# Routing and norms reordered in a fused attention and expert kernel

**Trace summary.** One profiled execution on the slowest core, in us unless ns is written; L12 is line 12 of the kernel. 1 busy time (PEld: TensorE's weight loads), 2 busy tenths in 40 slices (PEclk: granted clock), 3 DMA queues, 4 the chain that ended last, 5 costly groups with the idle time before them and its releaser, 6 DMA issues.

```text
span 2187.7 us, 59387 instructions
## 1 busy us (share of the span) xinstructions
PE 1977.0 (90%) x17550; PEld 1877.8 (86%) x17550; DVE 1606.8 (73%) x5773; ACT 1188.7 (54%) x3994; POOL 1222.8 (56%) x2823
## 2 busy tenths in 40 slices
PE   3378999999999999999999999999997599999997
PEld 3367898999989899998989999899996499999997
DVE  3444888888888888888888888888876477777774
ACT  2343666566566656656665665666564255555553
POOL 0221666666666666666666666666656245555444
PEclk9686999999999999999999999999999699999999
DMA  9467444544454454444445544544453244444432
GB/s 201 85 193 202 127 124 118 135 123 114 116 135 117 118 136 125 114 115 132 121 118 132 130 112 115 132 122 118 128 132 83 57 76 75 74 74 74 74 48 25
DMA packets 306911, 248.89 MB, mean 114 GB/s; under 512 B 87010, under 2 KB 299585, under 8 KB 306801
## 3 DMA queue, kind: packets, MB, share of 16 engines
q1 hardware_dynamic: 249788, 217.03, 38.6%
q0 software_dynamic: 41984, 19.26, 6.7%
q10 hardware_dynamic: 15093, 12.03, 2.0%
HBM read 121.13 MB, written 108.18 MB: 105 GB/s over the span
## 4 chain that ended last, share of the span: by engine, by line
PE 33%; POOL 30%; issue 23%; DVE 5%; ACT 3%; DMA 3%; POOLq 2%; SPq 0%; ACTq 0%; DVEq 0%
PE bank L1609 29%; POOL slot_rows L783 8%; POOL probs_n L807 4%; POOL probs_n L806 3%; POOL tick L685 2%; PE bank L1774 2%; POOL rs L727 2%; ACT probs L994 2%; DMA bias_raw<-in_L_attn_b_qkv 1%; POOL x_norm L745 1%; PE bank L1907 1%; POOL x_norm L746 1%; POOL rms L753 1%; POOLq L479 1%; POOL out_rows L888 1%
## 5 line engine op out<-in xcount | busy, mean ns | idle before, releaser
L806 POOL TENSOR_TENSOR probs_n<-probs,row_inv 83x128 f32<-83x128 f32 x512 | 207.8, 406 | 245.3 <-DVE row_inv L1336 244.2
L994 ACT ACTIVATE probs<-bank,neg_max 83x165 f32<-83x165 f32 x512 | 197.9, 391 | 192.2 <-DVE neg_max L1331 189.5
L888 POOL DMA_INDIRECT out_rows<-y_out,token_i x128 | 205.6, 1607 | 86.6 <-issue 74.9
L783 POOL DMA_INDIRECT slot_rows<-z_row,slot_i x128 | 220.6, 1724 | 40.3 <-issue 37.3
L1609 PE MATMUL bank<-xt_h,wq_h 128*128 128x166 f32 x768 | 213.3, 278 | 2.0 <-DVE o_l L1352 2.0
L1609 PE MATMUL bank<-xt_l,wq_hb 128*128 128x166 f32 x768 | 213.4, 278 | 0.0
L1609 PE MATMUL bank<-xt_h,wq_l 128*128 128x166 f32 x768 | 213.2, 278 | 0.0
L1609 PE MATMUL bank<-xt_h,wq_hl 128*128 128x166 f32 x768 | 213.1, 278 | 0.0
L1774 PE MATMUL bank<-ident,probs_n 83*128 83x83 f32 x1024 | 142.5, 249 | 77.0 <-DVE pt_h L1343 54.3
L1609 PE MATMUL bank<-xt_l,wq_h 128*128 128x166 f32 x768 | 212.0, 276 | 0.0
L807 POOL TENSOR_TENSOR probs_n<-probs,row_inv 83x126 f32<-83x126 f32 x512 | 211.2, 413 | 0.0
(11 more groups left out here) (257 smaller groups left out, 8140.8 us busy)
## 6 DMA issues: line engine op xcount, KB each, us to landing
v_rows<-v_out SPq DMA_DIRECT2D x128, 288.0 KB, 2.6
v_rows<-v_out SPq DMA_DIRECT2D x128, 240.0 KB, 3.5
v_h<-v_rows SPq DMA_DIRECT2D x64, 384.0 KB
v_l<-v_rows SPq DMA_DIRECT2D x64, 384.0 KB
v_rest<-v_rows SPq DMA_DIRECT2D x192, 126.0 KB
q_h<-q_h SPq DMA_DIRECT2D x32, 330.0 KB, 3.5
slot_rows<-empty_row ACTq DMA_DIRECT2D x8, 1313.0 KB
zs_in<-slot_rows SPq DMA_DIRECT2D x32, 328.2 KB
```

The lines of the kernel that those rows point to most:

```text
L783: pool.indirect_dma_start(out=slot_rows, out_offset=bass.IndirectOffsetOnAxis(ap=slot_i[0:m, t, k:k + 1], axis=0), in_=z_row[0:m, t, :], i ...
L806: nc.gpsimd.tensor_tensor(probs_n[:, g % 2, t, 0:KEYS], main, inv.to_broadcast([T0, KEYS]), ALU.mult)
L888: pool.indirect_dma_start(out=out, out_offset=bass.IndirectOffsetOnAxis(ap=token_i[:, c, t:t + 1], axis=0), in_=y_out[:, c % 2, t, :], in_ ...
L994: nc.scalar.activation(probs[:, g % 3, t, 0:S], src[:, t, 0:S], ACT.Exp, bias=neg_max[:, g, t:t + 1], accum_out=row_sum[:, g, t:t + 1]).th ...
```

**Starting point.**

| what | value |
|---|---|
| median of 3 runs | 2187.55 us (2183.1 to 2193.69) |
| profiled execution | 2189.47 us, span 2187.7 us |
| TensorE / VectorE / ScalarE / GpSimd busy, of the span | 90% / 73% / 54% / 56% |
| TensorE busy, 0 to 200 us | 106.05 us, mean granted clock 0.82 |
| TensorE busy, 700 to 1100 us (turns) | 384.70 us, granted clock 1.00 |
| TensorE busy, 1600 to 1720 us (last turn, last routing) | 86.56 us, granted clock 0.89 |
| TensorE busy, 1720 to 2187 us (experts) | 438.13 us, granted clock 0.97 |

**Reference program.**

```python
h = concatenate([patches @ W + b + pos, txt])             # 32 x 165 x 192
q, k, v = split(layernorm(h) @ W_qkv + b_qkv)             # reshaped to 8 heads
h = h + (softmax(q @ k.T) / sqrt(192)) @ v @ W_proj + b_proj
z = layernorm(h)
p = softmax(z @ gate_w.T);  w, e = top_k(p, 2)            # weights divided by their sum
slot = position of the token in its expert's queue (cumulative count, capacity-limited)
buf[slot] = z
y = buf + (silu(g) * u) @ w2   with g, u = rmsnorm(2 * buf) * norm_w @ w13
h = h + sum over the 2 experts of w * y[slot]
```

**Modification.** Steps are counted as in the code, from 2 to 10. The polish of the second norm's scale on GpSimd goes behind head 3. Its application on VectorE goes to the end of step 4, the turning of z behind the value chunk of step 5. The squares for the row scale move from VectorE to ScalarE. x is turned behind head 0. The choice of the experts goes to steps 8 and 9. The counts come before the q chunks, value chunk 6 between the q and the k chunks. On GpSimd the ranks and the scatter come before the first norm of sequence i + 2. The last sequence has its own rows, `z_last`. The third part of each q and k chunk (the ends of two heads, 64 rows each) is emptied for two chunks at once, with columns of weights and bias put in another order for it (one more DMA for the bias); VectorE's `qk_low` follows the same pairs. Five of the eight clears of the slots are issued before the first x, the other three in steps 3, 5 and 7 of the first turn. The core of the diff (left out: the new order of the weight columns, the start-up's chunk order, the same order in the DMA queue, and places where only `z_row` becomes `z_of(b)`):

```diff
 KEYS = 128
+EARLY_CLEARS = 5
 REST = 42
...
-            return uses + y[1:]
+                uses += [v[s - 4]] if 4 <= s < 10 and leads else []
+                uses += routing[0:1] if s == 5 and follows else []
+            if not leads:
+                return uses + routing[2:] + y[1:]
+            return uses + (routing[2:] if follows else []) + q + v[6:7] + k + v[7:] + y[1:]
...
+        def z_of(b):
+
+            return z_last if isinstance(b, int) and b == LAST else z_row
...
+        def tail_banks(part, kind, n):
+
+
+            begin = {"before": 0, "first": uses.size("before")}.get(part, uses.size("before") + uses.size("first"))
+            first = (begin + uses.lists[part].index((kind, n - 1))) % GB
+            assert first + 1 < GB
+            return ring_banks[:, first:first + 2, 2 * SP:2 * SP + S].rearrange("p k s -> p s k")
...
-            def ln2_scale(b):
+            def ln2_start(b):
                 wait(ln2_stats, b + 1)
                 rs_start(1)
+
+            def ln2_polish():
                 rs_polish(1).then_inc(ln2_rs, 1)
 
             def normed(g, i):
                 normed(1, i)
                 normed(2, i)
                 if follows:
-                    ln2_scale(i - 1)
+                    ln2_start(i - 1)
                 normed(3, i)
+                if follows:
+                    ln2_polish()
                 normed(4, i)
                 residual(i)
                 normed(5, i)
                 normed(7, i)
                 if follows:
                     rms_scale(i - 1)
+                if follows:
+                    rank(i - 1)
+                    if part == "last":
+                        ln2_start(i)
+                        ln2_polish()
+                    scatter(i - 1)
                 if two_follow:
                     ln1_start(i + 2)
                     step(rs_polish(0), carry=True)
                     for t in range(2):
                         ln1_apply(t)
-                if follows:
-                    rank(i - 1)
-                    scatter(i - 1)
...
             def qk_high(i, part, kind, n):
                 src = use(part, i, (kind, n))
-                src = src[:, 0:3 * SP].rearrange("p (k s) -> p k s", k=3)
+                src = src[:, 0:2 * SP].rearrange("p (k s) -> p s k", k=2)
                 main, pair = (q_h[:, 0, :], q_h[:, 1, :]) if kind == "q" else (k_h, k_hl)
-                r = pair[:, 0:ROWS].rearrange("p (s j) -> p j s", j=HEADS)
-                pairs = main[:, 0:ROWS].rearrange("p (s j) -> p s j", j=HEADS)
-                nc.scalar.copy(pairs[:, :, 2 * n:2 * n + 2], src[:, 0:2, 0:S].rearrange("p k s -> p s k"))
-                nc.scalar.copy(r[0:64, 2 * n, :], src[0:64, 2, 0:S])
-                nc.scalar.copy(r[0:64, 2 * n + 1, :], src[64:128, 2, 0:S]).then_inc(ring_act, 1)
+                by_token = lambda t: t[:, 0:ROWS].rearrange("p (s j) -> p s j", j=HEADS)
+                last = nc.scalar.copy(by_token(main)[:, :, 2 * n:2 * n + 2], src[:, 0:S, :])
+                if n % 2:
+                    a.wait_ge(main_low, (0 if part == "before" else i * 4 + 4) + 2 * (kind == "k") + n // 2 + 1)
+                    ends = tail_banks(part, kind, n)
+                    for half in range(2):
+                        js = slice(2 * (n - 1) + 2 * half, 2 * (n - 1) + 2 * half + 2)
+                        last = nc.scalar.copy(by_token(pair)[0:64, :, js], ends[64 * half:64 * half + 64])
+                last.then_inc(ring_act, 1)
...
+            def squares(b):
+                a.wait_ge(z_ready, b + 1)
+                for t in range(2):
+                    nc.scalar.activation(square[:, t, :], z_of(b)[:, t, 0:D], ACT.Square,
+                                         accum_out=rms[:, 0, t:t + 1]).then_inc(z_squares, 1)
...
                 exps(i, 0)
                 exps(i, 1)
                 for s in STEPS:
-                    if part == "first" and s - 2 < E:
-                        clear_slots(s - 2)
-                    if part == "first" and s == HEADS + 2:
+                    if part == "first" and s in (3, 5, 7):
+                        clear_slots(EARLY_CLEARS + (s - 3) // 2)
+                    if part == "first" and s == 9:
                         clear_out()
-                    if s == 2 and leads:
-                        xt_high(i, part, i + 1)
                     if s < HEADS + 2:
                         probs_t_h(i, s - 2)
                     if s < HEADS:
                         exps(i, s)
+                    if s == 2 and leads:
+                        xt_high(i, part, i + 1)
                     if s == 7 and follows:
                         route_exps(i - 1)
                     if s >= 3:
                         o_high(i, part, s - 3)
+                    if 4 <= s < 10 and leads:
+                        v_evac(i, part, i + 1, s - 4)
                     if s == 5 and follows:
                         zt_evac(part, i, i - 1)
-                    if s >= 4 and leads:
-                        v_evac(i, part, i + 1, s - 4)
+                        squares(i - 1)
                 if leads:
-                    for kind in "qk":
-                        for n in range(4):
-                            qk_high(i, part, kind, n)
+                    for n in range(4):
+                        qk_high(i, part, "q", n)
+                    v_evac(i, part, i + 1, 6)
+                    for n in range(4):
+                        qk_high(i, part, "k", n)
                     v_evac(i, part, i + 1, 7)
...
+            a.wait_ge(h_loaded, 32)
+            for e in range(EARLY_CLEARS):
+                clear_slots(e)
             xt_high(0, "before", 0)
...
             turn(0, "first")
             with a.Fori(1, LAST) as i:
...
-                by_token = lambda t: t[:, 0:ROWS].rearrange("p (s j) -> p s j", j=HEADS)[:, :, js]
-                nc.vector.tensor_tensor(by_token(lm), src[:, 0:2, 0:S].rearrange("p k s -> p s k"), by_token(hm).bitcast(F32), ALU.subtract)
-                r = by_chunk(pair)
-                for k in range(2):
-                    j = 2 * n + k
-                    dst = by_chunk(q_l1)[0:64, j, :] if kind == "q" else r[64:128, j, :]
-                    last = nc.vector.tensor_tensor(dst, src[64 * k:64 * k + 64, 2, 0:S], r[0:64, j, :].bitcast(F32), ALU.subtract)
-                last.then_inc(ring_dve, 1)
+                last = nc.vector.tensor_tensor(by_token(lm)[:, :, js], src[:, 0:S, :], by_token(hm)[:, :, js].bitcast(F32), ALU.subtract)
+                if n % 2 == 0:
+                    last.then_inc(main_low, 1)
+                else:
+                    ends = tail_banks(part, kind, n)
+                    for half in range(2):
+                        js = slice(2 * (n - 1) + 2 * half, 2 * (n - 1) + 2 * half + 2)
+                        dst = by_token(q_l1)[0:64, :, js] if kind == "q" else by_token(pair)[64:128, :, js]
+                        last = nc.vector.tensor_tensor(dst, ends[64 * half:64 * half + 64], by_token(pair)[0:64, :, js].bitcast(F32), ALU.subtract)
+                    last.then_inc(ring_dve, 2)
 
             def v_low(i, part, n):
...
 
             def route_slots(b):
                 v.wait_ge(slots_ranked, b + 1)
+                if z_of(b) is z_last:
+                    v.wait_ge(rows_scattered, 64 * LAST)
...
             def ln2_apply(i, earliest):
                 v.wait_ge(ln2_rs, i + 1)
-                if not earliest:
+                if not earliest and z_of(i) is z_row:
                     v.wait_ge(rows_scattered, i * 64)
                 for t in range(2):
-                    last = apply(z_row[:, t, 0:D], h_mid[:, t, :], 1, t)
+                    last = apply(z_of(i)[:, t, 0:D], h_mid[:, t, :], 1, t)
                 last.then_inc(z_ready, 1)
-
-            def ln2_squares(i):
...
                     if s == 2:
                         invs(i, 1)
-                    if s == 2 and leads:
-                        xt_low(i, part)
                     if s < HEADS + 2:
                         probs_t_l(i, s - 2)
                     if s < HEADS:
                         invs(i, s)
-                    if s == 4 and follows:
-                        ln2_apply(i - 1, isinstance(i, int) and i == 1)
+                    if s == 2 and leads:
+                        xt_low(i, part)
                     if follows:
-                        if s == 7:
+                        if s == 8:
                             choose_likelihood(i - 1)
-                        if s == 8:
                             choose_most(0)
+                        if s == 9:
                             choose_first(0)
-                        if s == 9:
                             choose_most(1)
-                        if s == 10:
                             choose_first(1)
-                            choose_weights()
+                            choose_weights(i - 1)
                     if s >= 3:
```

(102 more changed lines are left out.)

1 line of the change is left out of this document (removed).

**Effect.** The edit saved 1.1% of the run time.

The changed kernel takes 2164.92 us (median of 4 runs, 2162.45 to 2167.42) against 2187.97 us, a ratio of 0.989 with a 95% interval of 0.987 to 0.991: 23 us faster, where 45 us were forecast.

What follows compares the result with a forecast made beforehand. TensorE was taken to set the pace, busy 384.70 of 400 us in the repeated turn. 2187.5 - 30 (turns) - 7 (start) - 8 (end) = 2142 us; predicted 2143 us, range 2115 to 2176.

Steps and rivals of the forecast that it cites:

- 30, 8 and 7: Microseconds forecast as saved: 30 in 30 turns, 8 at the end, 7 in the start and first turn.
- the 0.37 us before head 3: TensorE's gap waiting on GpSimd each turn; with the polish behind head 3, all 0.37 us were to go.
- the 0.62 us before head 7: TensorE's gap waiting on VectorE each turn; with the likelihood off step 7's front, all 0.62 us were to go.
- x behind head 0: Four transposes fill head 1's 0.46 us gap, but head 0's gap grows by about as much: no net gain.
- Paired ends of q and k: The q and k ends take half as many operations, but the engines relieved had slack there; no size given.
- The start and the end: Start: 25 us won in the first turn, 18 paid back, 7 taken; end: z's own row buffer gives 8 us.
- The feared loss: Scatter ahead of GpSimd's first norm might delay next head 0: 2 us in each of 30 turns, about 2203 us.

Runs made afterwards that it cites:

- gate a step later: Changed kernel with the routing's gate product, logits and exponentials one step later (steps 7, 7 and 8): 2159.83 us, loop 1451.9 us.

**Why the prediction was right in direction and nearly twice too large.**

The time fell by 23 us between the medians. Between the profiled executions it fell by 26.7 us: 15.8 us in the 31 turns, 6.4 us at the end and 4.5 us at the start. The forecast was 45 us (30, 8 and 7). Most of the excess is in the turns.

**The main cause**, the largest of the parts that were undone singly and about a third of the gain: the likelihood of the routing (three operations that make probabilities of the experts' exponentials) no longer stands in front of the low half of the turned probabilities on VectorE. With it alone back at the front of step 7 the kernel took 2173.1 us, 8.2 us more (6.4 us in the loop), and its fastest execution, 2170.2 us, is slower than any of the changed kernel. VectorE's timeline ahead of head 7, before (the first of the three operations, L1286, and the end of the low half, L1343, that TensorE waits for):

```profile
1002.52 0.17 DVE L1286 TENSOR_REDUCE r<-rt 83x2 f32<-83x16 f32 x1
1004.52 0.37 DVE L1343 SCALAR_TENSOR_TENSOR pt_h<-pt_h,low_rows,bank 128x166 fp32r<-128x166 f32 x1
```

and after (the same two are L1333 and L1392):

```profile
1036.75 0.25 DVE L1400 TENSOR_TENSOR o_l<-ring_banks,o_h 128x84 fp32r<-128x84 f32 x1 [0.43 <-ACT o_h L1047]
1038.07 0.37 DVE L1392 SCALAR_TENSOR_TENSOR pt_h<-pt_h,low_rows,bank 128x166 fp32r<-128x166 f32 x1
1038.37 0.15 DVE L1333 TENSOR_REDUCE r<-rt 83x2 f32<-83x16 f32 x1
```

Next are the rows of their own for the last sequence (6.4 us, by the traces, not undone alone), the early clears (2169.5 us with all of them back in the first turn, 4.6 us) and the polish behind head 3 (2168.0 us with it back; the medians do not separate it, the loop shows 4.4 us). These add up to about the gain, but that proves nothing, since parts that were undone singly need not add; in the loop the two that were undone account for 10.8 of 15.8 us.

The table shows one turn in pieces, mean of the turns from 700 to 1100 us, in us from start to start in TensorE's timeline:

| piece of the turn | before | changed | polish ahead | likelihood in front | half of v's low part | gate a step later |
|---|---|---|---|---|---|---|
| head 3's transposes | 1.03 | 0.24 | 1.02 | 0.24 | 0.25 | 0.24 |
| value chunk 1 and z's turn | 1.19 | 1.19 | 1.13 | 1.16 | 1.14 | 1.22 |
| step 6: value product, gate, chunk 2 | 2.67 | 3.01 | 2.65 | 3.00 | 2.96 | 1.69 |
| step 7: scores to chunk 3 | 2.95 | 3.13 | 2.89 | 3.14 | 2.94 | 4.17 |
| step 8: head 6's turn to chunk 4 | 2.89 | 2.67 | 2.68 | 2.89 | 2.48 | 2.87 |
| the rest | 37.21 | 37.16 | 37.13 | 37.12 | 37.13 | 37.16 |
| turn | 47.94 | 47.40 | 47.50 | 47.55 | 46.90 | 47.35 |

(With the gate a step later, the gate counts in step 7.)

**The step that failed: waits were summed as if each could be taken away alone.** The forecast said that the 0.37 us before head 3 and the 0.62 us before head 7 go, 1.0 us a turn. Head 3 gave more than that, 0.79 us from start to start, since the idle row counts only the second half of the wait; head 7 gave less, 0.22 us. That the two come to the forecast 1.0 us is luck. The forecast put at nothing what TensorE would meet next: 0.52 us of it came back. TensorE now comes to the gate before ScalarE has copied the turned z, and to step 7 before VectorE has the low part that head 6 needs: step 6 grew by 0.34 and step 7 by 0.18 us. With the polish back ahead of head 3, step 6 and step 7 shrank again (2.65 and 2.89 us), and the turn was only 0.11 us longer. The copy of z was no earlier for that: it ended 4.46 us after the start of head 3's transposes instead of 4.36 (mean of the same turns), and TensorE, held up at head 3, came to the gate at 4.84 us. With the gate a step later, its wait turned up in steps 7 and 8. TensorE's waits in a row are not a sum: removing the first shows the next.

**What the bound was.** Ahead of heads 6 and 7 TensorE waits for VectorE's queue. With half of each value chunk's low part left out, 0.2 us less work on VectorE for each chunk, and nothing else changed, the turn fell by 0.50 us and the kernel to 2152.1 us. Steps 7 and 8 fell by 0.2 us each, step 6, where the gate waits for ScalarE, by 0.05. So the six chunks of steps 4 to 9 did not give 6 x 0.2 us: VectorE itself waits between them (0.43 us for ScalarE's `o_h` in the row above), and the rows suggest that only the chunk behind that wait and ahead of the low half counts. That the squares had moved to ScalarE is not what makes these waits: with them in a step where ScalarE idles, step 8 took as long, and the loop fell by only 3.1 us. The Trainium skill, Perfetto Trace Analysis, section Optimization Strategies, says to shorten the engines that keep the matrix engine waiting; this run agrees (0.50 us a turn), but the engine to shorten was the one behind the second wait, not the one that the first wait named (GpSimd).

**Head 7 was half right.** Moving the likelihood does shorten its wait, but to 0.36 and not to 0. The mechanism holds: with the likelihood back ahead of step 7's work the wait is 0.62 us again, to the hundredth. Of the 0.36 us that are left, 0.2 hang on the value chunk ahead of the low half, as the run with smaller chunks shows.

**x behind head 0 gave nothing, as forecast.** With x put back ahead of head 0, the stretch to head 1's end takes 4.79 us either way. The loop is then even 4.0 us shorter, most of it by a shorter step 6 (2.93 us instead of 3.01), so this part of the change may cost a little. **Paired ends of q and k** gave nothing on TensorE's path either: the eight chunks take 13.41 us a turn before and after. They lighten VectorE, whose busy time from 700 to 1100 us fell from 327.25 to 295.79 us together with the squares; about 5 us of the loop's 15.8 (9 if x cost 4) stay with such parts, which were not undone one by one. The cause of these is open.

**The start and the end were rightly read, a little too large.** The early clears held the first x back by 16.8 us (105.95 to 122.73) where 18 were estimated, and from there to the end of the first turn it went 21.3 us faster (110.4 to 89.1) where 25 were estimated. The forecast gave a full queue as the reason for the long issues. No row shows the queue itself; of the clears in a row before, the first two took 0.63 and 1.41 us and the third 8.56. At the end TensorE's wait for z fell by 7.3 us (12.0 to 4.7), where 8 were forecast, and 6.4 arrived.

**The feared loss did not come.** The scatter ahead of the first norm might have pushed head 0 of the next turn back. It took the slack that GpSimd had behind the scatter and no more. Timeline of GpSimd at head 0 before:

```profile
1032.21 0.40 POOL L806 TENSOR_TENSOR probs_n<-probs,row_inv 83x128 f32<-83x128 f32 x1 [2.23 <-DVE row_inv L1336]
```

and after:

```profile
1017.72 0.38 POOL L766 TENSOR_SCALAR x_norm<-h_in,neg_mean,rs 83x64 f32<-83x64 f32 x1
1018.07 0.39 POOL L828 TENSOR_TENSOR probs_n<-probs,row_inv 83x128 f32<-83x128 f32 x1
```

GpSimd used to idle 2.23 us there. Now it goes from the norm straight to head 0, whose scale VectorE had ready at 1018.05 us. Another microsecond on GpSimd between the scatter and head 0 should then be paid in each turn; no run tried it.

**What to carry to other kernels.**

When several short waits follow one another in a loop, follow the time of the engine that waits to the next wait before adding them up: here 0.52 of the 1.0 us that two waits gave came back at the next products. A cheap test is to make one operation of the suspected engine smaller, and to see which waits fall and by how much; what is taken off that engine counts only behind its own last wait (here 0.50 us a turn for six operations of 0.2 us). Before moving work in a queue, read the idle time ahead of the next consumer there: it is the allowance.

**What was not expected of the hardware.**

The issue of a clear took very different times for the same shape. The chain that ended last of the changed kernel, 80 to 230 us (start, us, what):

```profile
98.89 0.63 ACTq L1052
99.56 3.02 ACTq L1052
102.61 7.89 ACTq L1052
110.53 6.93 ACTq L1052
117.49 5.20 ACTq L1052
```

Five equal transfers of 1313 KB: the first is issued in 0.63 us, the third in 7.89 us, and ScalarE does nothing else meanwhile. Spaced out over the first turn, the other three took 0.32, 0.32 and 0.50 us. The Trainium skill, Perfetto Trace Analysis, section What "DMA-bound" means, takes such slices on an issuing engine for descriptor generation. By that equal transfers should be issued in equal times, which is an inference from the page; the trace differs, and the length goes with what was issued just before. While the last three were issued, from 102.6 to 122.7 us, the DMA engines were 82 to 86% busy and moved 208 to 244 GB/s. At that rate 1313 KB take some 5.4 to 6.5 us (an estimate from this rate), about as long as an issue. So an issue seems to wait until an earlier transfer has moved; what it waits for is not shown directly.

The start and the first turn are also where the profiles differ most: in those of the seven kernels with the same early clears the first turn ended between 206.8 and 226.0 us (between 206.8 and 213.1 without the one that turns x ahead of head 0), the stretch from the loop's end to the end of the kernel took 493.9 to 496.2 us, and the loops of two kernels that differ in the first turn alone differ by 0.9 us. With one profile of each kernel, it is not shown that the spread of the executions arises there too. A gain of a few microseconds in the turns is better read from the loop than from the median.
